# The imaginary encoder's last layer, state by state, with each state's K and Q projections one group later

### What does this kernel compute?

```python
def enc(W1, b1, g, be, W2, b2):              # HID 2048; N = 4 states of D = 512
    h = gelu(_ln(x @ W1.T + b1, g, be))
    return (h @ W2.T + b2).reshape(Bsz, N, D)
sr, si = enc(er_...), enc(ei_...)            # the real and the imaginary encoder
qr, kr, vr = (heads(sr @ W.T + b) for q_r, k_r, v_r)   # 8 heads of 64
qi, ki, vi = (heads(si @ W.T + b) for q_i, k_i, v_i)
ar = qr.kr + qi.ki                           # per head, all pairs of states n, m
ai = qi.kr - qr.ki
w = softmax(sqrt(ar ** 2 + ai ** 2 + 1e-08) * HD ** -0.5)
out_r, out_i = w @ vr, w @ vi
attn_r, attn_i = out_r @ Wo_r.T + bo_r, out_i @ Wo_i.T + bo_i
...                                          # interference, superposition, measurement: z
h = relu(concatenate([z, r_x], 1) @ W_top1 + b_top1)   # r_x is also x above
y = relu(h @ W_top2 + b_top2) @ W_top3
```

### What was edited?

The chunks of the layer are cut anew: a chunk now holds 512 inputs of one state, and the states are computed one after the other, four chunks each (`state_part`). Thirteen of the 16 chunks are plain; the last one of each of the first three states is split. The K and Q weights of the imaginary part and all four chunks of `top_x` stream ahead of or between the layer's chunks, and the slots are given out by the order of use. State n is turned, and its K and Q are projected, inside the group of state n + 1; two V projections stand ahead of the last state's K and Q. The score products are cut into units by the state that completes them, and VectorE and GpSimd make those of the first three states inside the layer. Softmax takes states 0 and 1 first and then 2 and 3 (before, 0 and then 1 to 3). VectorE no longer adds the two halves of `top_x`, which are now summed in one bank. The core of the diff:

```diff
-W2_I = tuple(K_R + 1 + k for k in range(KX))
-K_I, Q_I, V_R, V_I = (W2_I[-1] + 3 + i for i in range(4))
+FIRST_W2_I = K_R + 1
+STREAM = ["k_i", ("top", 0)] + [("w2", 0, j) for j in range(KD)] + ["q_i"]
+for n in (1, 2, 3):
+    STREAM += [("w2", n, 0), ("w2", n, 1), ("top", n)] + ["v_r"] * (n == 3) + [("w2", n, 2), ("w2", n, 3)]
+STREAM += ["v_i"]
+W2_I = tuple(tuple(FIRST_W2_I + STREAM.index(("w2", n, j)) for j in range(KD)) for n in range(N))
+W2_I_FLAT = tuple(c for group in W2_I for c in group)
+K_I, Q_I, V_R, V_I = (FIRST_W2_I + STREAM.index(v) for v in ("k_i", "q_i", "v_r", "v_i"))
+TOPX = tuple(FIRST_W2_I + STREAM.index(("top", t)) for t in range(4))
...
-STATES += [(2, 0), (3, 0), (2, 1), (3, 1), (2, 2), (2, 3), (3, 2), (3, 3)]
-STATES += [(i, n) for i in (4, 5) for n in range(N)]
-SCORES = ((0, 0, 1), (0, 1, 2), (1, 0, 2), (0, 2, 4), (1, 2, 4), (2, 0, 2), (2, 2, 4), (3, 0, 2), (3, 2, 4))
...
+UNITS = (((0, 1, 0, 1),), ((0, 1, 1, 2), (1, 2, 0, 2)), ((0, 2, 2, 3), (2, 3, 0, 2), (2, 3, 2, 3)),
+         ((0, 2, 3, 4), (2, 3, 3, 4), (3, 4, 0, 2), (3, 4, 2, 4)))
...
 def is_plain(c):
-    return c >= INT or (W2_I[0] <= c <= W2_I[-1] and (c - W2_I[0]) % 2 == 0)
+    return c >= INT or (c in W2_I_FLAT and c not in [group[KD - 1] for group in W2_I[:3]])
...
-SOFT = (slice(0, 1), slice(1, N))
+SOFT = (slice(0, 2), slice(2, N))
...
+def slots():
+
+    last, table = [None] * SLOTS, {}
+    for c in range(1, WO):
+        if not is_plain(c):
+            s = min(range(SLOTS), key=lambda i: -1 if last[i] is None else used(last[i]))
+            table[c] = s, last[s]
+            last[s] = c
+    return table
+
+
+SLOT = slots()
...
+            deviation(1)
+            rows_out(0)
+            high(K_I)
+            high(TOPX[0])
+            for i in range(4):
+                hidden(1, i)
+            hidden_high(1, 3)
+            rows_out(1)
+            high(W2_I[0][3])
+            high(Q_I)
+
+            def state_split(n):
+                split_high(T_S[1] + n, 4 + n, hs_hi[1][:, 4 * n:4 * n + 4, :])
+
+            for n in (0, 1, 2):
                 state_row(1, n)
-            high(K_I)
-            for n in range(N):
-                split_high(T_S[1] + n, 4 + n, hs_hi[1][:, 4 * n:4 * n + 4, :])
-            high(Q_I)
-            act.wait_ge(w_used, used(TOPX[1]))
-            act.activation(top_part[:, :], bank(0), ACT.Copy).then_inc(part_done, 1)
-            high(V_R)
-            for i, n in STATES[2 * N:4 * N]:
-                row_out(i, n)
-                if (i, n) == (3, 2):
-                    high(V_I)
+                state_split(n)
+                high(TOPX[n + 1])
+                high((W2_I[1][3], W2_I[2][3], V_R)[n])
+                row_out(2, n)
+                row_out(3, n)
+            act.wait_ge(w_used, used(TOPX[3]))
+            act.activation(top_part[:, :], bank(TOP_X_BANK), ACT.Copy).then_inc(part_done, 1)
+            state_row(1, 3)
+            act.wait_ge(early_units, 1)
+            row_out(4, 0)
+            state_split(3)
+            row_out(4, 1)
+            row_out(2, 3)
+            high(V_I)
+            row_out(3, 3)
 
...
+            row_out(4, 2)
+            row_out(4, 3)
             magnitudes(0)
-            high(TOPX[2])
+            high(WO)
             exponentials(0)
-            rows_out(4)
-            high(TOPX[3])
-            high(WO)
             rows_out(5)
+            high(WO + 1)
             split_high(T_O[0], 0, ot_hi[:, 0])
-            magnitudes(1)
-            high(WO + 1)
-            exponentials(1)
             split_high(T_O[0] + 1, 1, ot_hi[:, 1])
...
+            def state_part(n, j):
+
+                c, out = W2_I[n][j], bank(4 + n)
+                if n == 0:
+                    pe.wait_ge(h_rows, 4 + j + 1)
+                if is_plain(c):
+                    loaded(c)
+                    for k in range(KD):
+                        last = pe.matmul(out, row[:, j, P * k:P * k + P], plain(c)[:, D * k:D * k + D],
+                                         start=j == 0 and k == 0, stop=False)
+                    if j == KD - 1:
+                        last = add_bias(out, B2[1] + n)
+                    last.then_inc(w_used, 1)
+                else:
+                    ready(c)
+                    pe.wait_ge(h_lo, 5)
+                    square(out, hs_hi[1][:, 4 * j:4 * j + 4, :], hs_lo[1][:, 4 * j:4 * j + 4, :], split_places(c),
+                           False, False)
+                    add_bias(out, B2[1] + n).then_inc(w_used, 1)
...
-            layer(W2_I, hs_hi[1], hs_lo[1], 4, B2[1], before=hidden_ready(1))
-            pe.wait_ge(qkv_rows, state_at(1, 0))
-            top_x(0, 0)
-            turn_states(1)
-            top_x(1, 0)
-            for i, n in STATES[2 * N:]:
+            state_part(0, 0)
+            pe.wait_ge(qkv_rows, state_at(1, TOP_X_BANK))
+            top_x(0)
+            for j in (1, 2, 3):
+                state_part(0, j)
+            for n in (1, 2, 3):
+                state_part(n, 0)
+                turn_state(1, n - 1)
+                state_part(n, 1)
+                top_x(n)
+                project(2, n - 1)
+                project(3, n - 1)
+                state_part(n, 2)
+                state_part(n, 3)
+            project(4, 0)
+            turn_state(1, 3)
+            for i, n in STATES[STATES.index((4, 1)):]:
                 project(i, n)
...
-            for u, (n, m0, m1) in enumerate(SCORES):
-                if n == 0:
-
-                    for m in range(m0, m1):
-                        dve.wait_ge(qkv_rows, state_at(2, m))
-                        dve.tensor_tensor(k_[0][:, m, :], k_[0][:, m, :], bank(QKV_BANK[2] + m), ALU.subtract)\
-                            .then_inc(k_diff, 1)
-                dve.wait_ge(qkv_rows, state_at(3, n))
-                if m0 == 0:
-                    dve.tensor_tensor(q[0][:, n, :], q[0][:, n, :], bank(QKV_BANK[3] + n), ALU.add).then_inc(q_sum, 1)
-                score(1, q[1], k_[1], n, m0, m1)
-                if u == 3:
-                    low(V_I)
-                pool_score(2, n, m0, m1)
-                if u == 3:
-                    added(0, 0)
-                if u == 4:
-                    maxima(0)
-                if u == 5:
-                    low(TOPX[2])
-                    weights(0)
-                if u == 7:
-                    dve.wait_ge(qkv_rows, state_at(4, N - 1))
-                    values(0, 0)
-            added(1, 1)
-            dve.wait_ge(pool_read, halves[0])
-            dve.sem_inc(scores_done, 1)
+            for n in (0, 1):
+                state_low(n)
+                low(TOPX[n + 1])
+                low(W2_I[n + 1][3])
+                difference(n)
+                total(n)
+                for unit in UNITS[n]:
+                    score_unit(unit, v_[0])
+            state_low(2)
             low(TOPX[3])
+            low(V_R)
+            difference(2)
+            total(2)
+            score_unit(UNITS[2][0], v_[0])
+            score_unit(UNITS[2][1], v_[0])
+            score_unit(UNITS[2][2], v_[0])
+            dve.wait_ge(dve_step, done[0])
+            dve.sem_inc(early_units, 1)
+            state_low(3)
+            low(V_I)
+            difference(3)
+            total(3)
+            dve.wait_ge(w_used, used(W2_I[3][3]))
+            score_unit(UNITS[3][0])
+            added(0, 0)
+            score_unit(UNITS[3][1])
+            maxima(0)
+            weights(0)
+            dve.wait_ge(qkv_rows, state_at(4, N - 1))
+            values(0, 0)
             low(WO)
+            score_unit(UNITS[3][2])
             dve.wait_ge(qkv_rows, state_at(5, N - 1))
             values(1, 0)
-            maxima(1)
...
             low(WO + 1)
+            split_low(S_O[0] + 1, 1, ot_hi[:, 1], ot_lo[:, 1])
+            score_unit(UNITS[3][3])
+            added(1, 1)
+            dve.wait_ge(pool_read, halves[0])
+            dve.sem_inc(scores_done, 1)
+            maxima(1)
             weights(1)
-            split_low(S_O[0] + 1, 1, ot_hi[:, 1], ot_lo[:, 1])
```

More of the change, by code:

```diff
@@ L62, in is_plain @@
 def is_plain(c):
-    return c >= INT or (W2_I[0] <= c <= W2_I[-1] and (c - W2_I[0]) % 2 == 0)
+    return c >= INT or (c in W2_I_FLAT and c not in [group[KD - 1] for group in W2_I[:3]])
 def splits(c):
     return sum(not is_plain(i) for i in range(c + 1))
[L71 to L77, removed]
-def used(c):
-    return c if c < WO else c - 2
+USE = list(range(1, FIRST_W2_I))
+for n in range(N):
+    USE += [W2_I[n][0]] + ([TOPX[0], W2_I[0][1]] if n == 0 else [W2_I[n][1], TOPX[n]]) + [W2_I[n][2], W2_I[n][3]]
+USE += [K_I, Q_I, V_R, V_I]
+USE += list(range(INT, INT + 2 * N))
+def used(c):
+    return USE.index(c) + 1
+def slots():
[7 more added lines that the diff above has]
+SLOT = slots()
 def width(c):
@@ L204, in build @@
         sm = place("sm", [P, 2, N, N * HEADS], F32)
-        mx = [place(f"mx{h}", [P, 2, (1, N - 1)[h] * HEADS], F32, d0 + 512 * h) for h in range(2)]
```

(134 more changed lines are left out.)

103 lines of the change are left out of this document (38 added, 65 removed).

### What does the profiler show before the change?

The page is one execution under the profiler, slowest core; times in us unless marked ns, Lnnn a source line. Parts: engine busy times, 40 slices in busy tenths (PEclk is TensorE's granted clock), DMA queues, the critical chain, the costliest instruction groups (busy, mean ns, idle before and its releaser), DMA issues.

```text
span 487.7 us, 4207 instructions; the slowest of 8 cores (479.6 to 487.7 us)
## 1 busy us (share of the span) xinstructions
PE 423.9 (87%) x1627; PEld 296.4 (61%) x1627; DVE 340.0 (70%) x289; ACT 222.6 (46%) x244; POOL 74.0 (15%) x46
## 2 busy tenths in 40 slices
PE   0598999899888999988989999755898999979887
PEld 0476676677666788745547788633646664424565
DVE  1669678868577684264848879889799228898552
ACT  2675666795565846713147335422214334320331
POOL 4000000041000000731000262430000003264000
PEclk9999999999999999999999999976999999988899
DMA  7999999999999991089899902205792042000000
GB/s 199 323 341 300 322 333 333 307 311 294 326 324 331 331 311 65 0 292 311 284 309 301 312 1 87 86 0 173 232 319 95 12 161 75 1 1 0 0 2 0
DMA packets 14027, 95.20 MB, mean 195 GB/s; under 512 B 1947, under 2 KB 2076, under 8 KB 2614
## 3 DMA queue, kind: packets, MB, share of 16 engines
q1 hardware_dynamic: 13878, 94.91, 60.5%
q0 software_dynamic: 128, 0.01, 0.0%
HBM read 94.91 MB, written 0.00 MB: 195 GB/s over the span
## 4 chain that ended last, share of the span: by engine, by line
PE 33%; DVE 25%; DMA 24%; ACT 10%; issue 5%; POOL 2%; SPq 0%; ACTq 0%; DVEq 0%; POOLq 0%
DMA raw<-w 24%; DVE w_lo L1015 9%; PE ps L819 7%; ACT w_hi L424 7%; PE ps L665 4%; PE ps L667 4%; PE ps L666 4%; DVE prod_v L1186 3%; PE ps L683 3%; PE ps L904 2%; DVE prod_v L1190 2%; POOL prod_p L359 2%; PE ps L711 2%; PE ps L693 1%; PE ps L910 1%
## 5 line engine op out<-in xcount | busy, mean ns | idle before, releaser
L1015 DVE TENSOR_TENSOR w_lo<-raw,w_hi 128x2048 fp32r<-128x2048 f32 x66 | 154.9, 2356 | 80.4 <-ACT w_hi L424 80.2
L424 ACT ACTIVATE w_hi<-raw 128x2048 fp32r<-128x2048 f32 x66 | 126.5, 1921 | 96.2 <-DMA raw<-w 92.9
L693 PE MATMUL ps<-w_hi,x_hi 128*128 128x512 f32 x128 | 37.5, 415 | 22.5 <-DVE w_lo L1015 22.1
L819 PE MATMUL ps<-raw,a_t 128*128 128x512 f32 x128 | 56.1, 592 | 0.0
L359 POOL TENSOR_TENSOR prod_p<-q_r,k_r 128x1024 f32<-128x1024 f32 (+1 forms) x13 | 35.1, 2715 | 83.5 <-DVE q_r L1203 62.1
L693 PEld LDWEIGHTS ps<-w_hi,x_hi 128*128 128x128 f32 x128 | 23.3, 193 | 32.6 <-DVE w_lo L1015 28.5
L665 PE MATMUL ps<-w_hi,hs_hi 128*128 128x512 f32 x96 | 38.5, 401 | 3.6 <-DVE q_r L1203 2.6
L819 PEld LDWEIGHTS ps<-raw,a_t 128*128 128x128 f32 x128 | 24.0, 190 | 27.5 <-issue 27.2
L348 POOL TENSOR_TENSOR hs_lo<-row,hs_hi 128x512 fp32r<-128x512 f32 x8 | 12.5, 1563 | 181.7 <-ACT hs_hi L443 181.7
L693 PE MATMUL ps<-w_hi,hs_hi 128*128 128x512 f32 x96 | 28.7, 421 | 11.1 <-DVE w_lo L1015 11.1
L666 PE MATMUL ps<-w_lo,hs_hi 128*128 128x512 f32 x96 | 38.1, 397 | 0.0
(11 more groups left out here) (212 smaller groups left out, 615.9 us busy)
## 6 DMA issues: line engine op xcount, KB each, us to landing
raw<-w SPq DMA_DIRECT2D x84, 1024.0 KB, 8.2
tail_w<-w SPq DMA_DIRECT2D x4, 1024.0 KB, 14.9
raw<-x SPq DMA_DIRECT2D x1, 1024.0 KB, 7.4
top_w<-top SPq DMA_DIRECT2D x1, 512.0 KB, 18.9
prow<-post_rows SPq DMA_DIRECT2D x1, 256.0 KB, 3.2
g_row<-post_rows SPq DMA_DIRECT2D x1, 256.0 KB, 3.8
be_row<-post_rows SPq DMA_DIRECT2D x1, 256.0 KB, 3.8
w3row<-w_row SPq DMA_DIRECT2D x1, 128.0 KB, 4.0
```

Source lines behind the costliest of these rows:

```text
L424: act.activation(hi[:, 0:width(c)], raw[:, c % RAWS, 0:width(c)], ACT.Identity).then_inc(hi_done, 1)
L693: pe.matmul(bank(base + b), a_hi[:, k, :], hi[:, at[b]], start=k == 0, stop=False)
L819: last = pe.matmul(out, a[:, k, :], wt[:, D * k:D * k + D], start=start and k == 0, stop=stop and k == KD - 1)
L1015: return dve.tensor_tensor(lo[:, at], raw[:, c % RAWS, at], hi[:, at].bitcast(F32), ALU.subtract)
```

### What were the times without the change?

| | before |
|---|---|
| time, median of 3 runs | 490.6 us (489.44 to 494.32) |
| profiled execution: time / span of its slowest core | 489.47 us / 487.7 us |
| spans of the 8 cores | 479.6 to 487.7 us |
| TensorE, VectorE, ScalarE, GpSimd busy | 87%, 70%, 46%, 15% |
| read from memory | 94.91 MB |

### What was expected?

Bound first by TensorE taking weights as they come, then by a VectorE chain; the layer becomes TensorE-bound. Marks at 291, 304, 317 and 346 us (346.66 before), the rest unchanged, gave 489.0 us, range 481 to 497.

### What happened to the run time?

The edit cost 2.4% of the run time.

The changed kernel is slower: 506.43 us median of 10 runs (500.78 to 537.98) against 490.48 us for the kernel before (10 runs, 489.34 to 499.85). The ratio is 1.0238, 95% interval 1.0196 to 1.0281.

A forecast was written before the change was run, and what follows sets the result against it.

The forecast's parts named there:

- K and Q loaded first remove the wait for weights; about 5 us of waits for the one weight slot; the layer ends near 291 us: Last layer, from 202 us: layer parts 54 us, tower parts 11, projections 18, turns 1, slot waits about 5.
- V of two states and K, Q of the last take it from there to 304 us: Behind the layer's end near 291 us: these projections were to take TensorE to 304 us.
- The last scores and the softmax of two states bring the first weighted values to 317 us: After 304 us: with V_I's split, first weighted values at 317 us, against 319.70 before.
- Behind them stand two score units instead of one, so the second state's values start near 346: Behind the first weighted values: second state's values near 346 us, against 346.66 before; what follows unchanged.
- The earlier scores are paid for by a later last state: little is left: Whole change: score products moved into the layer gain little, as the last state comes later; within 1% had chance 0.42.
- The way to the other side that was named: Shared slot stalls TensorE some 4 us in each of three groups, last state 10 us later, 498 us; slower side 0.22.

### Why was the prediction wrong?

The forecast was 489.0 us, in a range of 481 to 497, most likely no change; the kernel became 2.4% slower. The main cause of the measured outcome are two orders that the change brought along. It drew the last two tower chunks (`top_x`) ahead of the last state's K and Q, and it put the second softmax behind the two products with Wo. The second state's weighted values start 142.8 us behind the layer's first pass in the kernel before and 155.6 us behind it in the changed one (155.4 in a repeat). With the tower chunks put back alone it was 150.3 us, with the second softmax put ahead alone 148.8, with both 145.1. The span went with it: 489.3 (on another chip), 489.1 and 483.9 us, against 494.8 for the repeat of the changed kernel and 482.5 to 485.0 for the kernel before, both on the chip of the last two. That is nearly all of the loss.

The forecast itself had the second state's values at 346 us on the slowest core; they came at 357.5. Of these 11.5 us, 4.7 were missed up to the last Q (the start of the copy of the last state's imaginary Q), 3.9 from there to the first weighted values, and 2.9 from these to the second state's. Three steps failed, one in each stretch.

- **"K and Q loaded first remove the wait for weights; about 5 us of waits for the one weight slot; the layer ends near 291 us": this step failed.** The state was complete at 295.8 us. The sum of passes nearly held (an unsplit chunk took 3.43 us, 3.45 in the forecast). But the weights were still waited for: 4.0 us for a tower chunk whose transfer came late and 0.9 us for a plain chunk, with the DMA at 0.99 from 213 to 235 us. Two more waits of 1.4 us came from ScalarE's list, which splits the turned state first. None of these 7.6 us was for the slot: no run shows the 5 us that the sum gave to it. Behind the longest wait TensorE started a tower chunk's passes 0.43 instead of 0.23 us apart, and the chunk took 4.4 us instead of 2.74.
- **"V of two states and K, Q of the last take it from there to 304 us": 308.7 us, the delay carried on.** The 13 us of this step came out as 12.9. But the two V projections do not cost their 5.9 us: with them put behind the last K and Q, the last Q came 1.3 us later, since TensorE waited 4.7 us for the split of the last state, which VectorE makes behind the scores of the state before.
- **"The last scores and the softmax of two states bring the first weighted values to 317 us", 13 us behind the last Q: this step failed; it was 16.9 us.** It left out that GpSimd multiplies beside the softmax: two of its small VectorE instructions took 2.45 and 2.33 us instead of 0.23. With GpSimd kept idle there, both fell to 0.23 us and the stretch to 14.7, yet what was gained (2.2 us) was lost again in the next stretch (2.3 us).
- **"Behind them stand two score units instead of one, so the second state's values start near 346": this step failed.** It gave 29 us by what stands in VectorE's list and took for granted that it follows without a wait; it was 31.9 us. The second softmax had been moved behind the split of the second turned output on VectorE, and behind the row of the second product on ScalarE, so it waited for TensorE's products, the first of them with its passes 0.43 us apart; VectorE stood idle for 5.0 us there. With the softmax alone put ahead, the stretch fell to 25.5 us, from 30.7 on the same chip, and below the 27.0 us before the change.
- **"The earlier scores are paid for by a later last state: little is left": right in kind, but more was paid than saved.** The last Q came 18.0 us later (medians of the cores) and the stretch behind it became 10.7 us shorter, which leaves a loss of 7.2 us at the first values. Two tower chunks account for 8.9 of the 18.0 us, as their return showed. In the kernel before they stood in a stretch where TensorE was busy 13.49 of 25 us; drawn forward, they stand where it is busy 86.35 of 94 us.
- **The way to the other side that was named (the slot's stalls of some 4 us in each of three groups, 498 us) was not the way.** The waits were 4.0, 1.4 and 1.4 us, none of them for the slot. That 498 us lies near the measured time is chance.

### What carries over to other kernels?

When work is moved between stages, ask which engine is full in the stage it goes to: two chunks that had filled idle time of TensorE cost 8.9 us on the last state's way once they stood ahead of it. When an instruction list is cut anew, follow each wait across the engines, not the sum of one engine's instructions: one softmax moved behind a split on VectorE and a copy on ScalarE cost 5.2 us without a single instruction more. Look at what a wait is really for: three waits that the forecast put down to a shared weight slot were for a transfer and for the order of ScalarE's list. And a change of many parts is best judged by undoing parts: with two orders undone its main idea came out about even (a span of 483.9 us against 482.5 to 485.0 on the same chip), which the whole could not show.

### What did the runs show of the hardware?

A small VectorE instruction with two operands in SBUF was held until GpSimd's product, begun just before it, had ended. GpSimd's timeline in the changed kernel (start, length; the second line is the last of the three products of the first):

```profile
311.83 6.99 POOL L402 TENSOR_TENSOR prod_p<-q_r,k_r 128x1024 f32<-128x1024 f32 x3 [13.89 <-DVE q_r L1209]
316.42 2.39 POOL L402 TENSOR_TENSOR prod_p<-q_r,k_r 128x1024 f32<-128x1024 f32 x1
321.94 2.39 POOL L402 TENSOR_TENSOR prod_p<-q_r,k_r 128x1024 f32<-128x1024 f32 x1 [3.13 <-DVE dots L1116]
```

The two products start 0.03 and 0.14 us ahead of the VectorE instructions. GpSimd ends at 318.82 and 324.33 us; the two held VectorE instructions (316.45 + 2.45 and 322.08 + 2.33) end at 318.90 and 324.41 us, 0.08 us later each time. Reductions, with one operand, ran at their usual 1.22 us beside GpSimd (315.12). The Trainium skill, "SBUF — State Buffer", section "SBUF: two separate sides", describes the ports that the two engines share as "an exclusive lock, not a bandwidth split", which a VectorE operation with two SBUF inputs needs against a GpSimd operation that reads SBUF; this trace agrees, with 2.45 us for an instruction of 0.21 us.

A row of the kernel before fits this. Its first weighted values (319.70 us) took 3.33 us, its second, of the same shape, 2.28 us, and GpSimd was multiplying until 320.88 us:

```profile
315.25 5.63 POOL L359 TENSOR_TENSOR prod_p<-q_r,k_r 128x1024 f32<-128x1024 f32 x2 [7.05 <-DVE q_r L1203]
```

That the longer time comes from GpSimd was not tried in that kernel.

The new chunks are read in rows of 2 KB instead of 8 KB: the packets rose from 14,027 to 20,170 for the same 94.91 MB. The median time from issue to landing over all 84 chunks was 8.0 us, 8.2 us before, but only 16 of them are new. From 213 to 235 us, where the DMA is nearly full, it moved 295 GB/s at a share of 0.99, before 302 GB/s at 0.94: some 7% less for the same share. So a small price is likely; it was not tried by itself.
